# Moving the split of the second feed-forward weights into the next step, and taking two steps of a layer out of the loop

## The chip, the cores and the metric

The kernel runs on one core of a Trainium2 chip. The metric is the device time of one execution in microseconds; the median over timed runs stands for a kernel.

## The reference, cut to what matters

32 sequences of 128 tokens go through a four-layer transformer tower of width 256 with 16 heads and a feed-forward of 1024; a rotary attention block and a mixture of eight experts follow. Only the tower is touched by the change:

```
x = tok_emb[idx] + pos_emb[:t]
for l in range(4):
    h = layernorm(x, ln1_w[l], ln1_b[l])
    q, k, v = h @ wq[l], h @ wk[l], h @ wv[l]           # 16 heads of 16
    attn = softmax(where(causal, q k^T / 16, -inf))
    x = x + (attn @ v) @ w_proj[l] + b_proj[l]
    h2 = layernorm(x, ln2_w[l], ln2_b[l])
    x = x + relu(h2 @ w1[l] + b1[l]) @ w2[l] + b2[l]
x = x + rotary_attention(layernorm(x)); x = x + experts(layernorm(x))
```

Products keep float32 accuracy by a split of each operand into a 16-bit high part and a 16-bit remainder (hi and lo). For the weights this is done once per layer: hi is the scaled weight rounded to float16, lo is the scaled weight minus hi.

## The kernel before, in words

The 32 sequences form 8 groups of 4 (NG = 8). Work is a software pipeline over 42 steps: in step n, role A is the first part of attention of a group (layernorm, transposes, q and k products), role B the scores, softmax and value products of the group before (n-1), and role C the projection, second layernorm and feed-forward of the group n-2. A layer has 8 steps; steps 0 to 33 do the tower, later ones rotary attention. A step has 16 slots, and every engine runs its own list of work slot by slot, written out by hand in `step` of each engine's block; semaphores alone order the engines against each other. There is no planner.

In a slot PE does in this order: value products of A's group (slots 0 and 1, L785), one transposed score block for the softmax (`scores_t`, L756 and L757), the scores two slots ahead (L742, L745), a value product with the probabilities (L771, L772), then C's product of the slot; A's transposes stand at slots 4 and 5, its q and k products (L804) at 6 to 9. C's table gives context transposes at slots 2 and 3, projection (L826) at 4 and 5, transposes (L831) at 7, the first feed-forward product (L879) at 8 to 11 and the second (L888) at 12 to 15. DVE (VectorE) does the row maxima (L1082), the remainders (L1107, L1113, L1116, L1167, L1169), context scaling (L1087, L1090), residual sums (L1204), the layernorm statistics of C at slots 4 and 5 (L994, L998) and its normalising at slot 6 (L1004). ACT (ScalarE) does the shifts (L627), exponentials (L656) and the hi copies. POOL (GpSimd) does the remainder of the probabilities (L531), row sums and the inverse deviation.

At a change of layer two steps carry weight work, marked by the last argument of `step`: "a" (steps 0, 8, 16, 24: wq, wk, wv) and "c" (steps 1, 9, 17, 25: w_proj, w1, biases, w2). In a step "c" DVE does `prep_p` at slot 8, all of `prep_1` at slot 12 (hi of w1 in two instructions, L1036, then lo in two, L1008), and `prep_b` at slot 13. w1 and w2 are loaded into the same buffer `raw_f` (raw_1, raw_2). SyncE waits for the w1 split at the end of that step and then loads w2 (L418). After slot 15 ACT makes hi of w2 in one instruction (L683), and DVE waits for it and makes lo in one (`prep_2`, L1008). The next step's products with w2 stand at its slots 12 to 15.

`walk` calls `step` for each engine. Steps 0 and 1 are written out; then comes a hardware loop over three layers (l), which holds SyncE's loads of the next layer (`at_layer`), an inner hardware loop of three turns with two steps each, and two written-out steps ("a", "c"). The last layer has an inner loop of three turns of its own. So the inner loop's body ends at steps 3, 5 and 7 of the first layer (11, 13, 15, then 19, 21, 23, then 27, 29, 31 of the others), and the outer one's at steps 9, 17 and 25. A body's end is a jump back at steps 3 and 5 (and 11, 13, 19, 21, 27, 29) and at 9 and 17; at 7, 15, 23, 31 and 25 the loop is left.

Of the kernel before, what the change touches and what calls it, by code (L numbers as in the profile page):

```python
# [39 lines left out]
ALU = mybir.AluOpType  # L40
ACT = mybir.ActivationFunctionType
# [50 lines left out]
def tower_model_kernel(nc, ids, tok_emb, pos_emb, wq, wk, wv, w_proj, b_proj, ln1_w, ln1_b, ln2_w, ln2_b,  # L92
# [4 lines left out]
    def sb(name, shape, dt):  # L97
        return ctx.enter_context(nc.sbuf_tensor(name, shape, dt))
# [4 lines left out]
    def sem(name):  # L103
        return ctx.enter_context(nc.semaphore(name))
# [7 lines left out]
    half = sb("half", [P, GB], F32)  # L112
# [6 lines left out]
    raw_1 = raw_f[:, :].rearrange("p (k n) -> p k n", k=KD)  # L119
    raw_2 = raw_f[:, :].rearrange("p (k n) -> p k n", k=KF)  # L120
# [5 lines left out]
    w1s = sb("w1s", [P, 2, KD, FF], F16)  # L126
    w2s = sb("w2s", [P, 2, KF, D], F16)
# [7 lines left out]
    lnw16 = sb("lnw16", [P, 2, KD], F32)  # L135
# [75 lines left out]
    s_ld2 = sem("s_ld2")  # L211
# [4 lines left out]
    s_w1 = sem("s_w1")  # L216
    s_w2 = sem("s_w2")
    s_b1 = sem("s_b1")
    s_wh = sem("s_wh")
    s_w2h = sem("s_w2h")  # L220
# [13 lines left out]
    c_ready, c_hi, c_act, c_lo, c_free = sem("c_ready"), sem("c_hi"), sem("c_act"), sem("c_lo"), sem("c_free")  # L234
# [17 lines left out]
    def uc(n, rotary):  # L252
        return n * 4 + 12 * TOWER if rotary else n * 16
# [4 lines left out]
    def wait(eng, s, value):  # L258

        if not isinstance(value, int) or value > 0:  # L260
            eng.wait_ge(s, value)


    def walk(eng, step, at_layer=None, before_rotary=None):

        step(0, 0, 0, 0, 0, 0, "t", None, None, "a")  # L270
        step(1, 1, 1, 0, 0, 0, "t", "t", None, "c")
        with eng.Fori(0, L - 1) as l:
            if at_layer:
                at_layer(l)
            with eng.Fori(0, (NG - 2) // 2) as k:
                step(l * NG + k * 2 + 2, 0, k * 2 + 2, k * 2, l, l, "t", "t", "t", None)
                step(l * NG + k * 2 + 3, 1, k * 2 + 3, k * 2 + 1, l, l, "t", "t", "t", None)
            step(l * NG + NG, 0, 0, NG - 2, l + 1, l, "t", "t", "t", "a")
            step(l * NG + NG + 1, 1, 1, NG - 1, l + 1, l, "t", "t", "t", "c")
        if before_rotary:  # L280
            before_rotary()
        with eng.Fori(0, (NG - 2) // 2) as k:
            step(k * 2 + (TOWER - NG + 2), 0, k * 2 + 2, k * 2, L - 1, L - 1, "t", "t", "t", None)
            step(k * 2 + (TOWER - NG + 3), 1, k * 2 + 3, k * 2 + 1, L - 1, L - 1, "t", "t", "t", None)
        step(TOWER, 0, 0, NG - 2, L, L - 1, "r", "t", "t", "r")
        step(TOWER + 1, 1, 1, NG - 1, L, L - 1, "r", "r", "t", None)
        with eng.Fori(0, MB // GB // 2) as k:
            step(k * 2 + (TOWER + 2), 0, k * 2 + 2, k * 2, L, L, "r", "r", "e", None)
            step(k * 2 + (TOWER + 3), 1, k * 2 + 3, k * 2 + 1, L, L, "r", "r", "e", None)
        step(INST - 2, 0, NG - 2, NG - 4, L, L, "r", "r", "r", "w")  # L290
        step(INST - 1, 1, NG - 1, NG - 3, L, L, "r", "r", "r", "w")
        step(INST, 0, 0, NG - 2, L, L, None, "r", "r", "x")
        step(INST + 1, 1, 0, NG - 1, L, L, None, None, "r", None)
# [317 lines left out]
    def _(act):  # L611
        def split_hi(e, par, raw2=None):

            act.wait_ge(m_ld1, e * 16 + 16)
            nc.scalar.activation(e_w1s[par][:, 0], raw_1, ACT.Copy, scale=WS).then_inc(m_h1, 1)
            act.wait_ge(m_ld2, e * 16 + 16)
            nc.scalar.activation(e_w2s[par][:, 0], e_raw2 if raw2 is None else raw2, ACT.Copy, scale=WS).then_inc(m_h2, 1)

        def step(n, par, ga, gc, la, lc, A, B, C, prep):
            b, c = n - 1, n - 2  # L620
# [9 lines left out]
            for s in range(SLOTS):  # L630
                for k, kind, j in v_uses(B, s):
# [3 lines left out]
                                         scale=1.0 if B == "t" else WS).then_inc(a_hi, 1)  # L635
# [41 lines left out]

                if prep == "x" and s == X_SLOT:
                    split_hi(0, 0, e_raw2_0)
            if prep == "c":  # L680
                wait(act, c_ready, uc(c, False) + 16)
                act.wait_ge(s_ld2, la * 16 + 16)
                nc.scalar.activation(w2s[:, 0], raw_2, ACT.Copy, scale=WS).then_inc(s_w2h, 1)  # L683

        act.wait_ge(s_init, 2)
        walk(act, step)
# [37 lines left out]
    def _(pe):  # L724
        mm = nc.tensor.matmul

        def step(n, par, ga, gc, la, lc, A, B, C, prep):
# [111 lines left out]
            for s in range(SLOTS):  # L839
                if prep == "a" and s == PREP_A_SLOT:  # L840
                    bias_products_a(n, la)
                if prep == "c" and s == PREP_C_SLOT:
                    bias_products_c(n, la)
# [141 lines left out]
    def _(dve):  # L985
        V = nc.vector
# [20 lines left out]
        def split_lo(dst, raw, scale, hi):  # L1007
            return V.scalar_tensor_tensor(out=dst, in0=raw, scalar=scale, in1=hi, op0=ALU.mult, op1=ALU.subtract)  # L1008
# [17 lines left out]
        def prep_p(c, l):  # L1026
            dve.wait_ge(s_ldc, l * LOADS_C + LOADS_C)
            wait(dve, c_ready, uc(c, False) + 4)
            V.tensor_scalar(wp[:, 0], raw_p[:], WS, None, ALU.mult).then_inc(s_wh, 1)
            dve.wait_ge(s_wh, l * SPLITS + 3)  # L1030
            split_lo(wp[:, 1], raw_p[:], WS, wp[:, 0]).then_inc(s_wp, 1)

        def prep_1(c, l):
            wait(dve, c_ready, uc(c, False) + 14)
            for kt in range(KD):
                V.tensor_scalar(w1s[:, 0, kt, :], raw_1[:, kt, :], lnw16[:, 1, kt:kt + 1], None, ALU.mult).then_inc(s_wh, 1)  # L1036
            for kt in range(KD):
                dve.wait_ge(s_wh, l * SPLITS + 4 + kt)
                last = split_lo(w1s[:, 1, kt, :], raw_1[:, kt, :], lnw16[:, 1, kt:kt + 1], w1s[:, 0, kt, :])
            last.then_inc(s_w1, 1)  # L1040

        def prep_b(c, l):

# [8 lines left out]
            dve.wait_ge(s_b1, l + 1)  # L1052
            V.tensor_scalar(b1c[:], b1c[:], WS, None, ALU.mult).then_inc(s_bias_c, 1)

        def prep_2(c, l):
            dve.wait_ge(s_w2h, l + 1)
            split_lo(w2s[:, 1], raw_2, WS, w2s[:, 0]).then_inc(s_w2, 1)

        def split_lows(e, par, raw2=None):

# [14 lines left out]
        def step(n, par, ga, gc, la, lc, A, B, C, prep):  # L1075
            b, c = n - 1, n - 2
# [22 lines left out]
            for s in range(SLOTS):  # L1099
# [92 lines left out]
                if prep == "c" and s == 8:  # L1192
                    prep_p(c, la)
                if prep == "c" and s == PREP_C_SLOT + 1:
                    prep_1(c, la)
                if prep == "c" and s == PREP_C_SLOT + 2:
                    prep_b(c, la)
            if prep == "c":
                prep_2(c, la)

        def residual(bank, g, j, scale):

# [124 lines left out]
```

## Time and profile before

| what | value |
|---|---|
| median of 3 timed runs (lowest to highest) | 2712.24 us (2711.05 to 2712.44) |
| the profiled execution: its time, its span | 2708.1 us, 2706.3 us |
| PE matmul, PE weight load busy | 84%, 62% of the span |
| DVE, ACT, POOL busy | 71%, 62%, 47% |
| mean granted clock of PE | 0.953 of full speed |
| tower: start of step 1 to start of step 32 | about 65 to 1938 us |
| load of w1 or w2: size | 1024 KB |

The profile shows one execution. The 1.8 us between its time and its span lie before the first and after the last instruction. Steps are marked below by the second group of value products on PE (L785, slot 1): "step 9" in a view is the stretch from that mark of step 9 to the mark of step 10, so it holds slots 1 to 15 of step 9 and slot 0 of step 10.

### The profile page before, as it was taken

What the parts mean: (1) busy time and instruction counts of PE and PEld (TensorE: products, weight loads), DVE (VectorE), ACT (ScalarE), POOL (GpSimd) and SP (SyncE); (2) the same over time, 40 slices, a digit from 0 to 9 for tenths busy, and PEclk for the clock granted to TensorE, in tenths of its full rate; (3) what the DMA queues carried; (4) which work ended last, traced back from release to release, by engine and by line L of the source; (5) the groups of instructions that cost most, each with busy time, mean ns of one, the idle gap of its engine ahead of it and who ended that gap; (6) DMA issues with size and microseconds to landing.
All of it is one profiled execution on the core that took longest, in us unless ns stands there. A gap on an engine that the chain in (4) does not pass through costs nothing.

```text
span 2706.3 us, 66440 instructions
## 1 busy us (share of the span) xinstructions
PE 2269.2 (84%) x22224; PEld 1666.2 (62%) x22224; DVE 1918.8 (71%) x3691; ACT 1677.0 (62%) x4110; POOL 1278.1 (47%) x1533
## 2 busy tenths in 40 slices
PE   3788989988888999888899989888888666667996
PEld 1566667766666666666666666666655444455764
DVE  3777777777777777777777777677777666565653
ACT  0666766656666766666666656666655556567652
POOL 4454445444454444444554444445444334574443
PEclk8899999999999999999999999999999888789998
DMA  6322322223222323422222343222222234333441
GB/s 152 91 56 57 72 58 54 48 64 84 49 48 57 71 55 57 100 49 49 49 48 56 71 72 64 49 49 48 48 48 48 63 72 100 64 92 127 137 135 42
DMA packets 174596, 186.30 MB, mean 69 GB/s; under 512 B 38161, under 2 KB 146577, under 8 KB 174225
## 3 DMA queue, kind: packets, MB, share of 16 engines
q1 hardware_dynamic: 167056, 164.77, 28.1%
q0 software_dynamic: 7168, 16.92, 2.1%
q8 instruction: 192, 3.15, 0.5%
q14 instruction: 180, 1.47, 0.2%
HBM read 129.20 MB, written 52.43 MB: 67 GB/s over the span
## 4 chain that ended last, share of the span: by engine, by line
PE 51%; DVE 19%; issue 14%; DMA 6%; ACT 4%; POOL 4%; DVEq 1%; SPq 1%; ACTq 0%; POOLq 0%
PE ps_c L879 13%; PE ps_c L888 12%; PE ps_a L804 4%; DVE negm L1082 3%; PE ps_a L785 3%; DVE a_x L1004 3%; DMA out_dram<-ks,e_idx 3%; PE ps_s L742 3%; PE ps_s L745 3%; PE ps_st L757 3%; PE ps_st L756 3%; PE ps_c L826 2%; DVE x L1204 2%; DVE c_x L1004 1%; ACT shift L627 1%
## 5 line engine op out<-in xcount | busy, mean ns | idle before, releaser
L531 POOL TENSOR_TENSOR pr_lo<-pr 128x512 f16<-128x512 f32 x640 | 693.5, 1084 | 1104.2 <-ACT pr L656 1088.7
L627 ACT ACTIVATE shift<-mask_ts,negm 128x128 bf16<-128x128 bf16 x2560 | 812.2, 390 | 243.0 <-DVE negm L1082 242.2
L1082 DVE TENSOR_REDUCE negm<-ps_s 128x4 f32<-128x512 f32 x640 | 437.3, 684 | 266.2 <-PE ps_s L745 265.7
L656 ACT ACTIVATE pr<-ps_st 128x512 f32<-128x512 f32 x640 | 371.7, 581 | 106.1 <-PE ps_st L757 106.0
L756 PE MATMUL ps_st<-ident,shift 128*128 128x128 bf16 x2560 | 372.7, 226 | 75.5 <-ACT shift L627 75.5
L879 PE MATMUL ps_c<-c_xt,w1s 128*128 128x512 f16 x1728 | 402.3, 383 | 7.9 <-DVE act L1172 4.8
L757 PE MATMUL ps_st<-qs,ks 128*128 128x128 f16 x2560 | 372.7, 225 | 3.8 <-issue 3.6
L888 PE MATMUL ps_c<-w2s,hid 128*128 128x256 f16 x3072 | 356.2, 272 | 0.7 <-issue 0.3
L756 PEld LDWEIGHTS ps_st<-ident,shift 128*128 128x128 bf16 x2560 | 257.4, 101 | 124.1 <-ACT shift L627 88.4
L742 PE MATMUL ps_s<-mask_ts,ident 128*128 128x512 bf16 x640 | 255.6, 399 | 67.6 <-DMA ks<-stack_d 53.4
L888 PEld LDWEIGHTS ps_c<-w2s,hid 128*128 128x128 f16 x3072 | 290.6, 98 | 34.7 <-DVE hid L1176 0.5
L757 PEld LDWEIGHTS ps_st<-qs,ks 128*128 128x128 f16 x2560 | 259.3, 101 | 42.1 <-issue 6.2
L879 PEld LDWEIGHTS ps_c<-c_xt,w1s 128*128 128x128 f16 x1728 | 159.8, 98 | 184.3 <-issue 7.3
L745 PE MATMUL ps_s<-ks,qs 128*128 128x256 f16 x1280 | 255.9, 283 | 0.0
L1172 DVE TENSOR_SCALAR act<-ps_c,b1c 128x512 f32<-128x512 f32 x256 | 188.1, 747 | 87.3 <-ACT hid L676 87.3
L676 ACT ACTIVATE hid<-ps_c,b1c 128x512 f16<-128x512 f32 x256 | 175.7, 687 | 94.7 <-PE ps_c L879 88.3
L771 PE MATMUL ps_o<-vs,pr 128*128 128x33 f16 x2560 | 214.6, 179 | 23.1 <-DVE o_hl L1090 20.5
L804 PE MATMUL ps_a<-a_xt,wa 128*128 128x512 f16 x768 | 191.1, 386 | 43.3 <-DVE qk_hl L1116 38.5
L771 PEld LDWEIGHTS ps_o<-vs,pr 128*128 128x128 bf16 x2560 | 189.9, 98 | 40.1 <-issue 15.9
L772 PE MATMUL ps_o<-vs,pr_lo 128*128 128x33 f16 x2560 | 211.5, 178 | 0.0
L516 POOL TENSOR_TENSOR x<-x,row 128x256 f32 (+1 forms) x256 | 191.5, 748 | 0.0
L1204 DVE SCALAR_TENSOR_TENSOR x<-ps_c,x 128x512 f32 (+1 forms) x144 | 99.2, 689 | 121.9 <-PE ps_c L888 94.7
(133 smaller groups left out, 3733.3 us busy)
## 6 DMA issues: line engine op xcount, KB each, us to landing
stack_d<-qk_hl SPq DMA_DIRECT2D x80, 512.0 KB, 2.8
qs<-stack_d SPq DMA_DIRECT2D x160, 256.0 KB, 5.0
ks<-stack_d SPq DMA_DIRECT2D x320, 128.0 KB, 4.8
raw_f<-in_L_tok_w_dram SPq DMA_DIRECT2D x8, 1024.0 KB, 5.8
raw_f<-in_L_ffn_W_dram SPq DMA_DIRECT2D x8, 1024.0 KB, 5.4
pr<-in_L_ffn_W_dram SPq DMA_DIRECT2D x7, 1024.0 KB, 6.4
out_dram<-x SPq DMA_DIRECT2D x8, 512.0 KB, 6.9
tokens_d<-c_x SPq DMA_DIRECT2D x4, 512.0 KB, 6.2
```

The costliest lines, as they stand in the source:

```text
L531: nc.gpsimd.tensor_tensor(pr_lo[:, s % 4].rearrange("p h t -> p (h t)"), flat, hi_view(flat), ALU.subtract).then_inc(p_lo, 1)
L627: last = nc.scalar.activation(shift[:, u % 2, h, :], mask_ts[:, :], ACT.Identity, bias=negm[:, u % 4, h:h + 1])
L656: nc.scalar.activation(pr[:, s % 4], ps_st[s % 2][:], ACT.Exp, scale=SCORE).then_inc(p_exp, 1)
L742: mm(dst[:], ident16[:], mask_ts[:, :].unsqueeze(1).broadcast_to([P, 4, T]), start=True, stop=False)
L745: last = mm(dst[:, 2 * z:2 * z + 2, :], qs[:, pi, p, tok(bb)], ks[:, pi, p, :, tok(bb)], start=False, stop=z == 1)
L756: mm(dst[:, h, :], shift[:, u % 2, h, :], ident16[:], start=True, stop=False)
L757: last = mm(dst[:, h, :], ks[:, pb, p, h % 2, tok(bb)], qs[:, pb, p, tok(bb)], start=False, stop=True)
L771: mm(dst, hi_view(pr[:, u % 4, h, :]), v, start=True, stop=False)
L804: last = mm(ps_a[:, :], w, a_xt[:, kt, hx, :], start=z == 0, stop=z == len(terms) - 1)
L879: last = mm(bank[:, :], w[:, hw, kt, P * j:P * j + P], c_xt[:, kt, hx, :], start=z == 0, stop=z == len(terms) - 1)
L888: last = mm(bank[:, D * i:D * i + D], hid[:, hx, kt, T * bb:T * bb + T], w[:, hw, kt, :], start=z == 0, stop=z == len(terms) - 1)
L1082: V.tensor_reduce(negm[:, u % 4, :], ps_s[u % 2][:], AX_X, ALU.max, negate=True).then_inc(mx, 1)
```

## The change

In `walk`, the first two of the six plain steps of a layer are written out ahead of the inner loop, with the mark "2" on the first; the inner loop has two turns instead of three. SyncE's loads for the next layer (`at_layer`) and those for rotary attention (`before_rotary`) come after these two steps in its list. The lo part of w1 moves from slot 12 to slots 14 and 15, one instruction each. The split of w2 leaves the end of step "c": ACT makes hi in two halves at the end of slots 3 and 4 of the next step, DVE makes lo in two halves at the end of slots 5 and 6.

```diff
+PREP_2_SLOTS = (3, 4)
...
         with eng.Fori(0, L - 1) as l:
+            step(l * NG + 2, 0, 2, 0, l, l, "t", "t", "t", "2")
+            step(l * NG + 3, 1, 3, 1, l, l, "t", "t", "t", None)
             if at_layer:
                 at_layer(l)
-            with eng.Fori(0, (NG - 2) // 2) as k:
+            with eng.Fori(1, (NG - 2) // 2) as k:
...
+        step((TOWER - NG) + 2, 0, 2, 0, L - 1, L - 1, "t", "t", "t", "2")
+        step((TOWER - NG) + 3, 1, 3, 1, L - 1, L - 1, "t", "t", "t", None)
         if before_rotary:
             before_rotary()
-        with eng.Fori(0, (NG - 2) // 2) as k:
+        with eng.Fori(1, (NG - 2) // 2) as k:
...
ACT, in step:
+                if prep == "2" and s in PREP_2_SLOTS:
+                    half = PREP_2_SLOTS.index(s)
+                    if half == 0:
+                        act.wait_ge(s_ld2, la * 16 + 16)
+                    k = slice(KF // 2 * half, KF // 2 * half + KF // 2)
+                    nc.scalar.activation(w2s[:, 0, k, :], raw_2[:, k, :], ACT.Copy, scale=WS).then_inc(s_w2h, 1)
-            if prep == "c":
-                wait(act, c_ready, uc(c, False) + 16)
-                act.wait_ge(s_ld2, la * 16 + 16)
-                nc.scalar.activation(w2s[:, 0], raw_2, ACT.Copy, scale=WS).then_inc(s_w2h, 1)
...
DVE:
-        def prep_2(c, l):
-            dve.wait_ge(s_w2h, l + 1)
-            split_lo(w2s[:, 1], raw_2, WS, w2s[:, 0]).then_inc(s_w2, 1)
+        def prep_2(l, half):
+            dve.wait_ge(s_w2h, l * 2 + half + 1)
+            k = slice(KF // 2 * half, KF // 2 * half + KF // 2)
+            last = split_lo(w2s[:, 1, k, :], raw_2[:, k, :], WS, w2s[:, 0, k, :])
+            if half == 1:
+                last.then_inc(s_w2, 1)
...
                 if prep == "c" and s == PREP_C_SLOT + 1:
-                    prep_1(c, la)
+                    prep_1(c, la, None)
                 if prep == "c" and s == PREP_C_SLOT + 2:
                     prep_b(c, la)
-            if prep == "c":
-                prep_2(c, la)
+                if prep == "c" and s >= PREP_C_SLOT + 3:
+                    prep_1(c, la, s - PREP_C_SLOT - 3)
+                if prep == "2" and s - 2 in PREP_2_SLOTS:
+                    prep_2(la, PREP_2_SLOTS.index(s - 2))
```

`prep_1(c, l, None)` makes both hi parts of w1; `prep_1(c, l, low)` makes one lo part, and the second one tells SyncE that w1 is split.

## Rows read from the trace of the kernel before

**Rows 1.** Windows: steps 1, 3, 8, 9, 10, 11, 15, 19, 25, 27; columns in the first line.
```profile
core 0: us, PE busy (x) PEld busy (x) DVE busy (x) ACT busy (x) POOL busy (x), PEclk, DMA share, GB/s
69.53:126.00 56.47, 39.90 (x388) 30.55 (x389) 43.64 (x69) 34.82 (x92) 25.80 (x26) 0.85 0.34 76
185.20:245.33 60.13, 52.82 (x545) 39.05 (x545) 44.12 (x89) 40.11 (x103) 28.48 (x36) 1.00 0.27 55
...
545.52:614.89 69.37, 60.62 (x580) 44.76 (x581) 53.43 (x100) 41.87 (x104) 29.32 (x36) 0.95 0.30 63
614.89:673.21 58.32, 52.88 (x547) 39.16 (x545) 44.20 (x89) 39.25 (x101) 28.77 (x36) 1.00 0.42 97
673.21:734.33 61.12, 54.30 (x544) 39.99 (x545) 44.12 (x89) 39.78 (x102) 28.49 (x36) 0.97 0.27 54
...
911.50:969.30 57.80, 52.63 (x544) 39.20 (x545) 44.17 (x89) 39.61 (x102) 28.48 (x36) 1.00 0.28 56
...
1161.11:1222.43 61.32, 54.35 (x545) 39.90 (x546) 44.12 (x89) 40.07 (x103) 28.49 (x36) 0.97 0.27 54
1519.91:1589.50 69.59, 60.46 (x581) 45.15 (x581) 53.34 (x100) 42.25 (x104) 30.03 (x37) 0.95 0.28 62
...
1647.61:1707.23 59.62, 52.78 (x544) 39.09 (x544) 44.17 (x89) 39.60 (x102) 28.49 (x36) 1.00 0.28 56
482.37:545.52 63.15, 58.57 (x568) 44.30 (x569) 48.51 (x96) 39.73 (x102) 29.24 (x36) 0.95 0.27 51
```

**Rows 2.** Timeline of PE, start and duration in us, idle before and releaser in brackets.
```profile
730.27 0.39 PE L785 MATMUL ps_a<-wa,a_xt 128*128 128x256 f16 x2 [2.02 <-issue]
...
1584.32 0.27 PE L785 MATMUL ps_a<-wa,a_xt 128*128 128x256 f16 x1
...
969.30 0.28 PE L785 MATMUL ps_a<-wa,a_xt 128*128 128x256 f16 x1 [0.37 <-DVE vs L1107]
```

**Rows 3.** Timeline of PE around the ends of steps 1, 9 and 25.
```profile
116.89 0.19 PE L771 MATMUL ps_o<-vs,pr 128*128 128x33 f16 x1 [4.18 <-DVE o_hl L1090]
...
126.00 0.28 PE L785 MATMUL ps_a<-wa,a_xt 128*128 128x256 f16 x1 [2.26 <-DVE vs L1107]
...
601.77 0.18 PE L771 MATMUL ps_o<-vs,pr 128*128 128x33 f16 x1 [1.53 <-DVE o_hl L1090]
...
610.72 2.37 PE L785 MATMUL ps_a<-wa,a_xt 128*128 128x256 f16 x12 [2.26 <-issue]
...
1589.50 0.28 PE L785 MATMUL ps_a<-wa,a_xt 128*128 128x256 f16 x1 [2.63 <-DVE vs L1107]
```

**Rows 4.** Timeline of ACT and DVE at the end of step 9.
```profile
605.67 0.69 DVE L1082 TENSOR_REDUCE negm<-ps_s 128x4 f32<-128x512 f32 x1 [2.01 <-PE ps_s L745]
...
608.58 1.91 ACT L683 ACTIVATE w2s<-raw_f 128x2048 f16<-128x2048 f32 x1 [2.74 <-PE ps_c L888]
613.12 0.62 ACT L634 ACTIVATE vs<-ps_a 128x512 f16<-128x512 f32 x1 [2.64 <-PE ps_a L785]
...
610.52 2.29 DVE L1008 SCALAR_TENSOR_TENSOR w2s<-raw_f,w2s 128x2048 f16<-128x2048 f32 x1 [1.33 <-ACT w2s L683]
```

**Rows 5.** Timeline of DVE in slots 6 and 7 of step 10, and PE after it.
```profile
634.94 2.09 DVE L1004 TENSOR_SCALAR c_x<-x,c_mv,c_rs 128x256 f32 x4 [0.21 <-POOL c_rs L506]
636.96 0.74 DVE L1116 SCALAR_TENSOR_TENSOR qk_hl<-ps_a,bqk,qk_hl 128x512 f16<-128x512 f32 x1
...
638.02 1.46 PE L804 MATMUL ps_a<-a_xt,wa 128*128 128x512 f16 x6
```

**Rows 6.** Remainders on DVE: those of w1 (min/median/max ns), one of w_proj; POOL beside one.
```profile
L1008 DVE SCALAR_TENSOR_TENSOR w1s<-raw_f,lnw,w1s x8: 1270/1666/2083, 112.3 to 1575.2; 128x1024 f16<-128x1024 f32 x8
...
576.33 0.69 DVE L1008 SCALAR_TENSOR_TENSOR wp<-raw_p,wp 128x512 f16<-128x512 f32 x1
...
597.13 1.04 POOL L531 TENSOR_TENSOR pr_lo<-pr 128x512 f16<-128x512 f32 x1 [0.43 <-ACT pr L656]
```

**Rows 7.** Loads into raw_f: from issue to landing.
```profile
DMA to landing us min/median/max: 4.8/5.5/8.8
```

More of the change, by code:

```diff
@@ L279, in walk @@
             step(l * NG + NG + 1, 1, 1, NG - 1, l + 1, l, "t", "t", "t", "c")
+        step((TOWER - NG) + 2, 0, 2, 0, L - 1, L - 1, "t", "t", "t", "2")
+        step((TOWER - NG) + 3, 1, 3, 1, L - 1, L - 1, "t", "t", "t", None)
         if before_rotary:
             before_rotary()
-        with eng.Fori(0, (NG - 2) // 2) as k:
-            step(k * 2 + (TOWER - NG + 2), 0, k * 2 + 2, k * 2, L - 1, L - 1, "t", "t", "t", None)
-            step(k * 2 + (TOWER - NG + 3), 1, k * 2 + 3, k * 2 + 1, L - 1, L - 1, "t", "t", "t", None)
+        with eng.Fori(1, (NG - 2) // 2) as k:
+            step((TOWER - NG) + k * 2 + 2, 0, k * 2 + 2, k * 2, L - 1, L - 1, "t", "t", "t", None)
+            step((TOWER - NG) + k * 2 + 3, 1, k * 2 + 3, k * 2 + 1, L - 1, L - 1, "t", "t", "t", None)
         step(TOWER, 0, 0, NG - 2, L, L - 1, "r", "t", "t", "r")
@@ L1031, in prep_p, with prep_1 @@
             split_lo(wp[:, 1], raw_p[:], WS, wp[:, 0]).then_inc(s_wp, 1)
-        def prep_1(c, l):
+        def prep_1(c, l, low):
             wait(dve, c_ready, uc(c, False) + 14)
[L1035 to L1040, printed above, removed]
+            if low is None:
+                for kt in range(KD):
+                    V.tensor_scalar(w1s[:, 0, kt, :], raw_1[:, kt, :], lnw16[:, 1, kt:kt + 1], None, ALU.mult).then_inc(s_wh, 1)
+                return
+            dve.wait_ge(s_wh, l * SPLITS + 4 + low)
+            last = split_lo(w1s[:, 1, low, :], raw_1[:, low, :], lnw16[:, 1, low:low + 1], w1s[:, 0, low, :])
+            if low == KD - 1:
+                last.then_inc(s_w1, 1)
         def prep_b(c, l):
```

## The prediction

> **What bounds the kernel now.** I read the page's busy shares first (PE 84%, DVE 71%), then windows of one step each, then timelines of PE, ACT and DVE at the changes of layer. A plain step inside the tower takes 57.80 us, of which PE is busy 52.63 and DVE 44.17 [rows 1]. The rest of PE's idle time stands in the first half of a step, where C's layernorm and A's remainders run one after another on DVE; from slot 8 on PE has nothing to wait for. So a DVE stall in slots 3 to 7 reaches PE and is not made up, while DVE has room in slots 13 to 15 (idle 2.01 us before the maxima at 605.67 in step 9, [rows 4]).
>
> Three kinds of step are longer. Steps 3, 11 and 27, after which an engine jumps back in the inner loop, take 60.13, 61.12 and 59.62 [rows 1]; step 19 is as long as step 11 (61.32, [rows 1]). At the jump PE stands idle for 2.02 us with no releaser but "issue" [rows 2], and in the two 61 us windows the granted clock is 0.97 instead of 1.00. The step after a jump takes 58.32, 0.5 over the plain one. Steps "c" take 69.37 (step 9) and 69.59 (step 25) [rows 1]. Step 8 takes 63.15; nothing of it changes.
>
> **The change part by part, against the profiled time of 2708.1 us.**
>
> (1) Jumps. The inner loop has two turns, so one jump per layer goes: after steps 3, 11, 19 and 27. What is saved at them is 60.13 + 61.12 + 61.32 + 59.62 − 4 × 57.80 = 11.0, and 4 × 0.5 = 2.1 in the steps behind them: 13.1 in all. The outer jump behind steps 9 and 17 stays, as do four inner ones. Written-out steps and the entry to a loop cost nothing by the trace: at 1584.32 PE leaves the outer loop, enters the last inner one and starts its products with no idle time [rows 2]. Bounds: the four idle times alone, the shortest taken for all (1.8 from 59.62 − 57.80), 7; the sum above, 13.1. I take 12.5.
>
> The Trainium skill, "Runtime: NRT & Kernel Launch", section "Instruction fetch mechanics", says that prefetch is purely sequential and that a taken branch out of the current window waits for a fetch. By that rule the saving is the whole of (1), and the trace agrees at both kinds of boundary (2.02 us at a jump, none at 1584.32).
>
> (2) Spreading w1's split. In step 9 the two hi and two lo instructions sit in one block, contexts come late, and PE idles 1.53 us before L771 [rows 3]. With only the hi parts there, PE does not wait. The lo parts (1.27 to 2.08 us each, [rows 6]) fall at slots 14 and 15, the first into DVE's idle 2.01, the second behind the last residual sum. Saving 1.53 each at steps 9, 17 and 25; at step 1, which has no role C and where the idle time is 4.18, about 2.9, since DVE is nearer the path there and each lo part keeps part of its price.
>
> (3) Taking w2's split away from the step's end. At step 9 this is worth nothing: ACT makes hi at 608.58 for 1.91, DVE lo at 610.52 for 2.29, done at 612.81, while PE's own idle time of 2.26 at the outer jump holds ACT's next work back to 613.12 [rows 3, 4]. The same at step 17. At steps 1 and 25 there is no jump and PE waits for DVE 2.26 and 2.63 us [rows 3] against 0.37 in a plain step [rows 2]: 1.9 and 2.3, less 0.2 at step 25 for the lo part of w1 that now stands there. Savings of (2) and (3): 4.8 + 1.5 + 1.5 + 3.6 = 11.4. If the outer jump did not cover it, another 2 at each of steps 9 and 17 would come on top.
>
> (4) Putting w2's split into slots 3 to 6 of steps 2, 10, 18 and 26. Half a hi is about 1.0 us on ACT (1.91 / 2 and a little). Half a lo is 1024 columns; from 2.29 for 2048 and 0.69 for 512 [rows 4, 6] a line gives 1.22. ACT's halves shift A's transposed high parts by 1.0; DVE then catches up to within 0.3 by slot 5, because it was waiting for PE there. DVE's first half stands ahead of the q remainder, its second behind normalise and ahead of the next q remainder at 636.96. Following DVE down the list, that remainder moves to 639.6, PE's k product, which must follow it, from 638.02 to 640.4 [rows 5], and from there PE has no slack. So 2.5 per layer, and 0.2 for PE's clock, since the wait before the q product grows to about the length of the idle times in the windows with a mean clock of 0.97 [rows 1, 2]: 2.7 × 4 = 10.8 lost. Lower bound 1.0 each (DVE's gaps of 0.2 and the like swallow the ACT part, and one half is hidden): 4. Upper bound: both lo parts at 2.08, ACT's 2.06 in series, so 6.2 each: 25.
>
> On the upper end bears the Trainium skill, "SBUF — State Buffer", section "Who interferes with whom": a DVE instruction with two SBUF inputs and a POOL one that reads SBUF block each other for the whole instruction. Before, the split ran while POOL stood idle; at slots 5 and 6 POOL is at work. The trace has that effect for w1's remainders: 2083 ns with POOL's L531 beside it at 597.13, 1270 without [rows 6]. By the rule (4) would cost up to 0.8 more per half, 6.5 in all. I take none of it, since normalise at 634.94 pays such a collision already (2.09) and the two would only change places.
>
> (5) Loads. SyncE's load of w2 waits for w1's split, now at the end of slot 15. It lands 4.8 to 8.8 us later [rows 7]; ACT wants it at the end of slot 3; slot 6's normalise stands 20 us behind the mark of slot 1 (634.94 − 614.89, [rows 1, 5]), so 4 us per slot, and slot 3 ends some 12 us behind that mark. The loads for the next layer go out two steps later and are wanted five steps after that, near 290 us. The steps that follow on SyncE's queue wait for remainders of slot 5 and later. PE wants w2 at slot 12, five slots after it is split. Zero; if w2's load came late, ACT would stall for the difference, at most about 1 in step 2.
>
> Sum: −12.5 − 11.4 + 10.8 = −13.1, so the profiled execution would take 2695.0. The median before is 4.1 above the profiled time; the same 13.1 off 2712.2 gives 2699.1.
>
> **The rivals.** (A) The jumps' cost stays: engines that got through the written-out steps faster wait at the loop's entry or at the first remaining jump, and (1) gives nothing. Then −11.4 + 10.8 = −0.6: 2711.6. For it: the idle time is "issue", whose cause the profile does not name. Against: 1584.32, and the plain length of steps 7 and 15. (B) The split lands in DVE's free time: (4) costs 4 and the sum is −19.9: 2692.3. For it: DVE is busy only 44 of 58 us. Against: those idle times stand in slots 8 to 15. (C) Slower: the inserted split is paid in series on ACT and DVE, with POOL's collisions and with PE's clock at half for some us after each longer wait. (1) to (3) bring 23.9, so it decides from 6.0 per layer. At 6.2 plus 1.2 of clock, 7.4, the sum is +5.7: 2717.9. For it: step 8, whose added DVE work in slot 2 costs 5.4 of step time (63.15 − 57.80) at 4.3 us more of DVE's busy time (48.51 − 44.17, [rows 1]). Against: the step's later parts are ordered so that PE only meets the last of the delays. (D) The change does what it says, but part of w1's lo in slots 14 and 15 holds the next step back by 1 each: 2703.
>
> **How the numbers follow.** My forecast 0.55, (B) 0.17, (D) 0.13, (A) 0.10, (C) 0.05. This kernel's runs tell 0.2%, 5.4 us, from no change. (A) is within it, (C) mostly slower; of the forecast and (D) some 0.04 falls within it too. So faster 0.83, same 0.13, slower 0.04. The range leaves out (C), most of (A) and the far end of (B): 2689 to 2709.
>
> **What would show it.** Steps 3, 11, 19 and 27 at 57.8 with no "issue" idle time behind them; steps 4, 12 and 20 at 57.8. No wait of L771 for L1090 in steps 9, 17 and 25; step 9 at 67.8 and step 25 at 66.0. The outer jump's idle time as before. Steps 2, 10, 18 and 26 longer by 2.5 to 2.9, with PE waiting before L804 for L1116. It is wrong if step 10 grows by over 4 (the collisions), if idle time marked "issue" shows at written-out steps, or if ACT's half waits for the load.

## The result and the profile after

The changed kernel takes 2687.56 us, the median of 5 runs (2683.23 to 2694.85); the kernel before takes 2711.32 over its 5 runs (2708.0 to 2712.44). The ratio is 0.9917, with a 95% interval of 0.9899 to 0.9936. In a second set on another occasion it was 2682.93 against 2708.83, ratio 0.9904 (0.9888 to 0.9921). The forecast was 2699.1 with a range of 2689 to 2709: faster was right, the size was not. 13.1 us were forecast off the profiled time, and the two profiled executions differ by 20.5 (2708.1 and 2687.56), the medians by 23.8. The result lies just below the range.

Windows of the changed kernel come first, over the tower (from the mark of step 1 to that of step 32) and over single steps: 1, 2, 9, 10, 11, 25. The columns are those of [rows 1].

```profile
70.66:1919.39 1848.73, 1665.91 (x16888) 1239.55 (x16889) 1407.31 (x2767) 1227.93 (x3098) 892.73 (x1105) 0.98 0.30 61
...
70.66:119.86 49.20, 37.68 (x388) 28.63 (x389) 40.31 (x68) 32.72 (x91) 26.90 (x25) 0.86 0.32 66
119.86:180.50 60.64, 54.46 (x544) 39.73 (x545) 46.52 (x91) 40.91 (x102) 29.55 (x36) 0.97 0.34 71
...
535.71:602.76 67.05, 58.82 (x581) 43.87 (x581) 50.97 (x99) 40.40 (x103) 29.34 (x36) 0.97 0.28 59
602.76:662.85 60.09, 53.18 (x550) 39.02 (x547) 46.38 (x91) 40.64 (x102) 29.62 (x36) 1.00 0.30 61
662.85:720.50 57.65, 52.51 (x544) 39.21 (x545) 44.17 (x89) 39.58 (x102) 28.50 (x36) 1.00 0.46 98
...
1502.91:1568.54 65.63, 60.27 (x580) 45.08 (x581) 51.02 (x99) 39.69 (x102) 29.33 (x36) 0.95 0.25 50
```

The reader is to hold these against [rows 1]: step 1 from 56.47 to 49.20, step 9 from 69.37 to 67.05, step 10 from 58.32 to 60.09, step 11 from 61.12 to 57.65, step 25 from 69.59 to 65.63. In the tower of the kernel before the same stretch is

```profile
69.53:1940.77 1871.24, 1674.48 (x16889) 1242.44 (x16889) 1408.90 (x2763) 1228.95 (x3094) 887.05 (x1105) 0.98 0.29 61
```

so the tower gains 22.5 us, and all of the change is in it. PE's busy time falls by 8.6 us, from 1674.48 to 1665.91, although its matmuls are the same: more of them run at the higher clock level, 2.4 instead of 1.2 GHz. Those 8.6 us can't be taken for a share of the 22.5, since a step can hold slower matmuls and be no longer. Step 15 took 57.80 us with PE busy for 52.63 before [rows 1], and now

```profile
899.44:957.23 57.79, 54.02 (x544) 40.50 (x545) 44.16 (x89) 39.59 (x102) 28.49 (x36) 0.97 0.29 56
```

What lies before step 1 and after step 32 is the same work; it differs from execution to execution by some us either way (in this one 1.1 and 0.9 longer, in the second profile of the changed kernel 2.4 shorter and 0.1 longer). Those few us belong to no part of the change.

PE's timeline at the places of [rows 3] and [rows 5]:

```profile
119.86 0.50 PE L792 MATMUL ps_a<-wa,a_xt 128*128 128x256 f16 x3 [0.83 <-DVE vs L1119]
...
599.12 1.48 PE L792 MATMUL ps_a<-wa,a_xt 128*128 128x256 f16 x12 [2.18 <-issue]
602.11 0.39 PE L749 MATMUL ps_s<-mask_ts,ident 128*128 128x512 bf16 x1 [1.06 <-issue]
...
623.24 1.47 PE L811 MATMUL ps_a<-a_xt,wa 128*128 128x512 f16 x6 [2.18 <-DVE qk_hl L1128]
627.66 0.82 PE L811 MATMUL ps_a<-a_xt,wa 128*128 128x512 f16 x3 [0.70 <-DVE qk_hl L1128]
...
1568.54 0.72 PE L792 MATMUL ps_a<-wa,a_xt 128*128 128x256 f16 x5 [0.37 <-DVE vs L1119]
```

The waits of 4.18, 1.53 and 2.63 us are gone or small. The outer jump's idle time is still there behind step 9 (2.18 and a second one of 1.06), but the products behind it take 1.48 us, where they took 2.37 before [rows 3]: here the clock did not fall behind the jump. The removed stall need not be the reason. The kernel with only the loops changed (e1, below) still waits 1.53 us ahead of this jump, and its clock stays up behind it as well:

```profile
605.21 1.48 PE L790 MATMUL ps_a<-wa,a_xt 128*128 128x256 f16 x12 [1.60 <-issue]
```

One idle time marked issue stands in a step that is written out, step 1:

```profile
113.47 0.58 PE L749 MATMUL ps_s<-mask_ts,ident 128*128 128x512 bf16 x1 [1.67 <-issue]
```

The prediction named this as a sign of being wrong. It is there in the second profile too (1.35), not in e7 and e8, whose step 1 is the same; what PE waits for there is not shown.

In step 10 of the changed kernel PE now waits 2.18 and 0.70 us for the q remainders on DVE. There the moved split stands:

```profile
621.30 1.22 DVE L1015 SCALAR_TENSOR_TENSOR w2s<-raw_f,w2s 128x1024 f16<-128x1024 f32 x1
622.44 0.74 DVE L1128 SCALAR_TENSOR_TENSOR qk_hl<-ps_a,bqk,qk_hl 128x512 f16<-128x512 f32 x1
623.71 2.10 DVE L1011 TENSOR_SCALAR c_x<-x,c_mv,c_rs 128x256 f32<-128x256 f32 x4
625.73 1.21 DVE L1015 SCALAR_TENSOR_TENSOR w2s<-raw_f,w2s 128x1024 f16<-128x1024 f32 x1
626.86 0.74 DVE L1128 SCALAR_TENSOR_TENSOR qk_hl<-ps_a,bqk,qk_hl 128x512 f16<-128x512 f32 x1
```

The table sets the steps' durations side by side, each worked out as the distance of two marks, in us. "Loops only" and the two columns after it are experiments below. Each column is one execution. Executions of the same code differ by up to 4 us in step 1, by some 2 in step 9, and by 0.1 in most plain steps.

| steps | before | after | loops only | loops, w2 moved | straight |
|---|---|---|---|---|---|
| 1 | 56.5 | 49.2 | 57.1 | 53.2 | 51.2 |
| 9 / 17 / 25 | 69.4 / 69.7 / 69.6 | 67.1 / 67.0 / 65.6 | 70.8 / 69.1 / 69.9 | 71.0 / 68.2 / 65.7 | 62.2 / 63.9 / 63.9 |
| 2 | 59.2 | 60.6 | 58.8 | 60.1 | 59.6 |
| 10 / 18 / 26 | 58.3 / 58.3 / 58.1 | 60.1 / 60.1 / 59.6 | 58.2 / 58.2 / 57.7 | 61.4 / 60.6 / 59.6 | 60.1 / 60.1 / 60.1 |
| 3 / 11 / 19 / 27 | 60.1 / 61.1 / 61.3 / 59.6 | 57.7 / 57.7 / 57.7 / 57.5 | 57.8 / 57.8 / 57.8 / 57.5 | 57.7 / 57.7 / 57.7 / 57.5 | 57.5 / 57.5 / 57.6 / 57.5 |
| 5 / 13 / 21 / 29 | 61.4 / 60.6 / 60.2 / 59.7 | 60.8 / 62.0 / 60.9 / 60.1 | 60.5 / 60.6 / 60.7 / 59.8 | 61.0 / 61.0 / 60.9 / 60.2 | 57.5 / 57.5 / 57.5 / 57.5 |
| tower | 1871.2 | 1848.7 | 1855.9 | 1858.1 | 1819.8 |

### The profile page after: what moved, and what is told of

The parts are those of the page before. It is cut to its first block, busy times and chain, and to the rows that moved or that the text cites. A ratio compares the mean times of both kernels' runs of the same rounds, so it can differ in the third digit from the quotient of the medians.

```text
span 2685.7 us, 65980 instructions
## 1 busy us (share of the span) xinstructions
PE 2260.2 (84%) x22224; PEld 1664.8 (62%) x22224; DVE 1916.8 (71%) x3695; ACT 1675.8 (62%) x4114; POOL 1283.9 (48%) x1533
## 4 chain that ended last, share of the span: by engine, by line
PE 53%; DVE 19%; issue 12%; ACT 6%; DMA 5%; POOL 2%; DVEq 1%; SPq 1%; ACTq 0%; POOLq 0%
PE ps_c L886 13%; PE ps_c L895 13%; PE ps_a L811 4%; PE ps_a L792 3%; DVE negm L1094 3%; DVE a_x L1011 3%; PE ps_s L749 3%; PE ps_s L752 3%; PE ps_st L763 3%; PE ps_st L764 3%; DMA out_dram<-ks,e_idx 2%; PE ps_c L833 2%; ACT shift L632 2%; DVE x L1218 2%; DVE raw_f L1136 2%
## 5 line engine op out<-in xcount | busy, mean ns | idle before, releaser
L521 POOL TENSOR_TENSOR x<-x,row 128x256 f32<-128x256 f32 (+1 forms) x256 | 191.5, 748 | 0.0
L1218 DVE SCALAR_TENSOR_TENSOR x<-ps_c,x 128x512 f32<-128x512 f32 (+1 forms) x144 | 99.2, 689 | 119.4 <-PE ps_c L895 97.7
```

## The experiments

**Loops only (e1).** The kernel before with the new `walk`; both splits stay in step "c".

```diff
-            with eng.Fori(0, (NG - 2) // 2) as k:
+            step(l * NG + 2, ...); step(l * NG + 3, ...)     # written out
+            with eng.Fori(1, (NG - 2) // 2) as k:
```

> Only the loops change: two steps of a layer are written out, the splits of w1 and w2 stay where they were before. Theory: the jumps behind steps 3, 11, 19 and 27 go and nothing takes their place. By the windows before, 11.0 at these four steps and about 1.5 to 2 in the steps behind them: 13 us faster in all, each of the four steps at 57.7 to 57.9. The end of step 9 stays as before (69.4), step 25 at 69.6. Rival 1: the loops carry more than the windows show (the changed kernel gained 20.5 in its profile where 13.1 was forecast): then this kernel is 18 or more faster. Rival 2: the idle time at the jumps only moves: 0 to 3 faster.

Measured: 2692.72 us against 2707.58, ratio 0.9948 (0.9931 to 0.9965); the medians are 14.9 apart. Steps 3, 11, 19 and 27 take 57.8, 57.8, 57.8 and 57.5, together 11.2 less than before. So these written-out steps carry no stall of their own, and the jumps are worth what the windows said (13 expected in all). Step 9, whose work is the same, takes 70.8 for 69.4. In its tower (1855.93 for 1871.24, 15.3 less) PE's busy time is 8.6 lower, but only 4.2 of that lies in the steps that lost a jump and in those behind them, which gain 12.7: the clock makes about a third of what these jumps cost. Its windows of the tower and of steps 3, 9 and 11:

```profile
67.82:1923.75 1855.93, 1665.92 (x16889) 1238.79 (x16889) 1408.12 (x2763) 1228.25 (x3094) 887.64 (x1105) 0.98 0.30 61
...
183.78:241.62 57.84, 52.61 (x544) 39.18 (x545) 44.24 (x89) 39.57 (x102) 28.68 (x36) 1.00 0.44 97
538.68:609.49 70.81, 60.96 (x581) 44.81 (x581) 53.38 (x100) 42.34 (x104) 29.70 (x37) 0.95 0.27 62
667.67:725.50 57.83, 52.60 (x544) 39.20 (x545) 44.23 (x89) 39.57 (x102) 28.68 (x36) 1.00 0.44 97
```

Step 11 had a mean granted clock of 0.97 before [rows 1] and has 1.00 here. A jump costs its idle time and, at some jumps, a stretch at 1.2 instead of 2.4 GHz behind it.

**Loops and w2's move (e2).** The changed kernel with w1's split back in one block at slot 12.

```diff
-                if prep == "c" and s >= PREP_C_SLOT + 3:
-                    prep_1(c, la, s - PREP_C_SLOT - 3)
+                    prep_1(c, la)                  # hi and lo, both at slot 12
```

> The loops change and w2's split moves to slots 3 to 6 of the next step; w1's split stays in one block at slot 12. Theory: against the kernel with only the loops changed, steps 9 and 17 don't move (the outer jump covers w2's split there), step 25 gains 2.3, step 1 gains 2, and steps 2, 10, 18, 26 lose 1.4 to 1.8 each as in the changed kernel: about 2 slower than the loops alone, 11 faster than before. The idle time of 1.53 before the value product of slot 14 stays in steps 9, 17 and 25, and that of about 4 in step 1. Rival: w2's split at the end of steps 9 and 17 was on the path too, and these steps gain 2 each: 15 faster than before.

Measured: 2690.13 against 2707.58, ratio 0.9937 (0.9912 to 0.9961), 17.5 faster where 11 was expected; its tower is 2.1 longer than that of the loops alone, about as expected. Against the loops alone, step 1 gains 4.0 (2 expected) and step 25 gains 4.2 (2.3 expected), while steps 9 and 17 come out 0.2 longer and 0.9 shorter. That fits a cover by the outer jump, which e9 below tests. The idle time at step 25's end falls from 2.64 to 0.37; the other 2 us are the clock, whose mean in step 25 rises from 0.95 to 0.97:

```profile
1507.79:1573.47 65.68, 58.78 (x581) 44.09 (x581) 51.09 (x99) 39.61 (x102) 29.32 (x36) 0.97 0.30 65
```

But the clock differs well ahead of the wait that went. From 38 to 50 us into step 25, a stretch in which PE is never idle, e1, e2 and the changed kernel show:

```profile
1543.23:1555.23 12.00, 12.00 (x90) 8.87 (x89) 4.68 (x9) 3.88 (x11) 2.17 (x3) 0.72 0.54 64
1545.79:1557.79 12.00, 12.00 (x104) 9.12 (x104) 6.32 (x12) 4.55 (x12) 3.31 (x5) 0.86 0.53 60
1540.91:1552.91 12.00, 12.00 (x89) 8.55 (x89) 4.67 (x9) 3.87 (x11) 2.17 (x3) 0.72 0.53 60
```

The removed wait stood at the step's end, 67 us in, so it can't have caused this. And the changed kernel, with the wait of slot 14 gone as well but the clock low for longer, needs the same 65.6 us.

Steps 2, 10, 18 and 26 pay 1.3 to 3.2 more than in the loops-only kernel, where 1.4 to 1.8 was expected; the mean clock in steps 10 and 18 is 0.97. The 1.53 us wait of slot 14 stays in steps 9, 17 and 25, as expected; that of step 1 is 2.38, where about 4 was expected.

**Loops and w1's spread (e3).** The changed kernel with w2's split back at the end of step "c".

```diff
-                if prep == "2" and s in PREP_2_SLOTS:   # ACT, two halves in the next step
+            if prep == "c":                             # ACT, whole, behind slot 15
+                act.wait_ge(s_ld2, la * 16 + 16)
+                nc.scalar.activation(w2s[:, 0], raw_2, ACT.Copy, scale=WS).then_inc(s_w2h, 1)
```

> The loops change and w1's lo parts move to slots 14 and 15; w2's split stays at the end of the same step. Theory: the move of w2 is what makes the move of w1 possible. w1 and w2 share a buffer, so w2's load can go out only behind the lo part of slot 15, and ACT at the step's end waits 5 to 6 us for it to land before it splits and goes on. PE is 1.5 earlier in steps 9, 17 and 25 but then waits: these steps come out 3 to 6 longer than before, step 1 about 2 longer, in all some 13 slower than the loops alone, near the time of the kernel before. Rival: the load is fast enough or covered by the outer jump, and the kernel is about 8 faster than the loops alone (21 faster than before).

Measured: 2716.17 against 2707.58, ratio 1.003 (1.0018 to 1.0043): 23 us slower than the loops alone, where 13 was expected. The cause is the one named. SyncE issues w2's load at 605.92, and the end of step 9 looks so on ACT and PE:

```profile
613.88 1.91 ACT L688 ACTIVATE w2s<-raw_f 128x2048 f16<-128x2048 f32 x1 [12.78 <-DMA raw_f<-in_L_tok_w_dram]
...
619.73 1.03 PE L790 MATMUL ps_a<-wa,a_xt 128*128 128x256 f16 x4 [9.81 <-DVE vs L1114]
```

8 us pass from the issue to ACT's start, PE idles 9.81, and step 9 takes 79.22 at a mean clock of 0.90. Steps 1, 9, 17 and 25 together are 20.6 longer than with the loops alone. So w1's spread is only possible because w2's split left the step: the two parts of the change can't be priced one by one and added.

**The halves four slots later (e4).**

```diff
-PREP_2_SLOTS = (3, 4)
+PREP_2_SLOTS = (7, 8)
```

> The changed kernel with the halves of w2's split four slots later: ACT at slots 7 and 8, DVE at slots 9 and 10. Theory: from slot 8 on PE has work without a gap and DVE has idle time, so the split that costs 1.4 to 1.8 per layer at slots 3 to 6 costs 0 to 0.5 there: steps 2, 10, 18 and 26 at 58.3 and the kernel 5 to 6 faster than the changed one, 28 faster than before. Rival: ACT and DVE stand in PE's way there too, since the first feed-forward product of each slot needs its bank emptied by both; then each step pays 2 to 4 and the kernel is 2 to 8 slower than the changed one.

Measured: 2692.26 against 2707.58, ratio 0.9935 (0.9915 to 0.9955). The theory fell and the rival holds: steps 10, 18 and 26 take 61.9, 61.9 and 61.3, 1.7 to 1.8 more than in the changed kernel. PE and DVE in slots 9 to 12 of step 10:

```profile
640.39 2.76 PE L886 MATMUL ps_c<-c_xt,w1s 128*128 128x512 f16 x12 [1.35 <-DVE act L1184]
645.40 0.19 PE L778 MATMUL ps_o<-vs,pr 128*128 128x33 f16 x1 [1.37 <-DVE o_hl L1102]
...
637.01 2.06 DVE L1015 SCALAR_TENSOR_TENSOR w2s<-raw_f,w2s 128x1024 f16<-128x1024 f32 x1
642.12 2.06 DVE L1015 SCALAR_TENSOR_TENSOR w2s<-raw_f,w2s 128x1024 f16<-128x1024 f32 x1
...
636.74 1.25 POOL L536 TENSOR_TENSOR pr_lo<-pr 128x512 f16<-128x512 f32 x1 [1.30 <-ACT pr L661]
641.54 1.55 POOL L536 TENSOR_TENSOR pr_lo<-pr 128x512 f16<-128x512 f32 x1 [3.55 <-ACT pr L661]
```

Each half lo takes 2.06 here, with POOL's subtraction beside it, and 1.22 at slots 5 and 6. The next block of DVE work there empties the banks for PE's next product, which waits at once. The Trainium skill, "SBUF — State Buffer", section "Who interferes with whom", says that a DVE instruction with two SBUF inputs and a GpSimd one that reads SBUF block each other; this trace agrees, with 0.84 us per half.

**More and less of DVE's share (e7), of ACT's share (e8).** Layers 0 to 2 carry one more instruction of 512 columns ahead of each half, on DVE in e7 and on ACT in e8; in layer 3 that engine's halves shrink to 8 columns, so that its part of w2 is not made anew there. Of each of these two kernels there is one execution.

```diff
+            if isinstance(l, int):                      # layer 3
+                last = split_lo(w2s[:, 1, 4 * half, 0:8], ...)
+            else:
+                split_lo(scratch, raw_2[:, 4 * half:4 * half + 2, :], WS, ...)
                 last = split_lo(w2s[:, 1, k, :], raw_2[:, k, :], WS, w2s[:, 0, k, :])
```

> The changed kernel, with DVE's share of the moved split enlarged in layers 0 to 2 and taken away in layer 3. Layers 0 to 2: each half lo at slots 5 and 6 is preceded by one more remainder of 512 columns (about 0.7 us) into memory that nobody reads. Layer 3: both halves write 8 columns only, so w2's lo part there is not made anew. Theory: what is put on DVE at slots 5 and 6 reaches PE nearly whole: steps 10 and 18 grow from 60.09 by 1.3 to 1.5, and step 26 falls from 59.63 by 1.5 to 1.8, to 58.0. Rival: the price is ACT's; then steps 10 and 18 grow by under 0.5 and step 26 stays above 59.2.

> The changed kernel, with ACT's share of the moved split enlarged in layers 0 to 2 and taken away in layer 3. Layers 0 to 2: each half hi at slots 3 and 4 is preceded by one more copy of 512 columns (about 0.6 us) into memory that nobody reads. Layer 3: both halves write 8 columns only, so w2's hi part there is not made anew. Theory: ACT's part is hidden, because DVE, not ACT, sets PE's start in slots 4 to 7: steps 10 and 18 grow by 0 to 0.4 and step 26 falls by 0 to 0.3. Rival: ACT's work delays A's transposed parts and with them everything: steps 10 and 18 grow by 1.2, step 26 falls by 1.5.

Measured, first the removal. Step 26 falls from 59.63 to 57.99 without DVE's share (1.6, as expected) and to 59.13 without ACT's (0.5, where at most 0.3 was expected). With more work, step 10 shows PE's waits

```profile
630.35 1.47 PE L813 MATMUL ps_a<-a_xt,wa 128*128 128x512 f16 x6 [2.78 <-DVE qk_hl L1134]
635.09 1.47 PE L813 MATMUL ps_a<-a_xt,wa 128*128 128x512 f16 x6 [1.28 <-DVE qk_hl L1134]
```

for DVE's extra work: 2.78 and 1.28 for 2.18 and 0.70. The k product starts 25.82 us behind its mark where it started 24.90 behind, and the step grows by the same 0.9 (61.02): of the 1.4 us put in, 0.9 arrives, less than the 1.3 to 1.5 expected. Step 2 grows more, by 2.6 (63.19), at a mean clock of 0.92. For ACT's extra work (e8):

```profile
623.29 0.66 PE L809 MATMUL ps_a<-cst,a_x 128*128 128x128 f32 x4 [0.40 <-DVE a_xt L1131]
626.88 1.47 PE L817 MATMUL ps_a<-a_xt,wa 128*128 128x512 f16 x6 [0.54 <-DVE a_xt L1131]
631.60 1.47 PE L817 MATMUL ps_a<-a_xt,wa 128*128 128x512 f16 x6 [2.18 <-DVE qk_hl L1134]
```

The waits for the q remainders are as in the changed kernel, and new ones of 0.40 and 0.54 stand earlier, behind A's transposed parts; the step grows by 0.8, over the 0.4 of the theory and under the 1.2 of the rival. ACT's share is mostly hidden, but its cover is nearly used up: of more, two thirds are paid, as with DVE. By the removal in step 26, DVE's halves are about three quarters of the 1.4 to 1.9 that the moved split costs a step.

**All tower steps written out (e5), with the old places of the splits (e9), with the halves one slot earlier (e10).**

```diff
-        with eng.Fori(0, L - 1) as l:
+        for l in range(L - 1):
-            with eng.Fori(1, (NG - 2) // 2) as k:
+            for k in range(1, (NG - 2) // 2):
```

> The changed kernel with all 32 tower steps written out: neither the loop over layers nor the inner loop is left up to step 32; the later loops stay. Theory: the idle time marked issue belongs to the jump alone. Then steps 5, 13, 21 and 29 fall from 60.1 to 62.0 to 57.8 (11.5 us in all), their followers lose about 1.5, and steps 9 and 17 lose the 2.1 and about 1.1 of idle time at the outer jump, 3 each: 18 to 20 us faster than the changed kernel, about 2668. No idle time marked issue above 0.6 us is left between steps 2 and 32. Rival: engines wait for instructions at written-out steps once there are more of them, or the jump's price moves: less than 8 gained.

Measured: 2656.37 against 2708.83, ratio 0.9807 (0.979 to 0.9825): 26.6 faster than the changed kernel of the same set, 52.5 faster than the one before, where 18 to 20 and about 2668 us were expected. No idle time marked issue above 0.6 us is left in the tower. Steps 5, 13, 21 and 29 take 57.5, steps 9 and 17 62.2 and 63.9. The surprise is that a plain step also falls, from 57.79 to 57.50, though there was no jump in it; with constants in place of loop counters the waits' values need no arithmetic. The changed kernel shows the same: step 27, whose layer is a constant, takes 57.49, and steps 3, 11 and 19, whose layer is the counter of the outer loop, take 57.65. Twelve such steps, by 0.3 to 0.4 each, make some 4 us. The window of step 5 and that of step 9:

```profile
294.93:352.42 57.49, 52.47 (x544) 39.27 (x545) 43.97 (x89) 39.60 (x102) 28.49 (x36) 1.00 0.27 56
530.16:592.39 62.23, 57.01 (x580) 43.59 (x580) 50.82 (x99) 39.73 (x102) 29.32 (x36) 1.00 0.25 52
```

> All 32 tower steps written out as in the straight version, but w1's split in one block at slot 12 and w2's whole split at the end of the step, as in the kernel before. Theory: in the looped kernels the outer jump hides w2's split at the ends of steps 9 and 17; without a jump it is on the path there as at step 25. Then PE waits for DVE 2.6 us at the end of all three (steps 9, 17 and 25 all at 67.5 to 70), steps 10, 18, 26 and 2 take 57.5 to 58.0 apart from step 2, and the change of splits is worth 9 to 13 us here (this kernel at about 2667) where it was worth about 7 in the tower of the looped one. Rival: DVE's work at the step's end is hidden for another reason, steps 9 and 17 stay near 64 to 65, and the moved splits are worth under 4 (this kernel at 2660 or less).

Measured: 2665.97 against 2708.32, ratio 0.984 (0.9823 to 0.9857), 9.6 us slower than the straight kernel. Its steps 9, 17 and 25 take 67.7, 67.8 and 67.7, and the end of step 9 shows both of the old waits:

```profile
589.48 0.18 PE L776 MATMUL ps_o<-vs,pr 128*128 128x33 f16 x1 [1.53 <-DVE o_hl L1095]
601.10 1.14 PE L790 MATMUL ps_a<-wa,a_xt 128*128 128x256 f16 x6 [2.55 <-DVE vs L1112]
```

In the kernel before, step 25 alone of these three has the second wait (2.63, [rows 3]); without a jump behind steps 9 and 17 it stands there too. That is the cover named in the prediction, taken away.

These kernels also tell a wait from the clock. Step 25 in the straight kernel (e5), here (e9), and in e10, where its work is that of e5:

```profile
1477.40:1541.29 63.89, 58.56 (x580) 44.52 (x581) 51.66 (x99) 39.72 (x102) 28.82 (x36) 0.97 0.26 51
...
1485.39:1553.09 67.70, 58.76 (x581) 44.12 (x581) 53.10 (x100) 42.23 (x104) 30.09 (x37) 0.97 0.30 64
...
1484.93:1550.52 65.59, 60.25 (x580) 45.16 (x580) 51.69 (x99) 39.72 (x102) 28.78 (x36) 0.95 0.25 50
```

At the same mean clock the two waits cost 3.8 us, about their length (1.53, and 2.55 less the 0.37 that stays). The clock alone, with the same waits, makes 1.7.

> The straight version with the halves of w2's split one slot earlier: ACT at the end of slots 2 and 3, DVE at the end of slots 4 and 5. Theory: the price is that of DVE's second half, which stands ahead of a q remainder that PE waits for; one slot earlier it stands ahead of the first q remainder, both halves fall before normalise, and DVE's idle 0.7 and 0.5 us of slot 4 take in a part of the first: steps 10, 18 and 26 at 58.8 to 59.8 instead of 60.06, the kernel 1 to 5 faster than the straight one. Rival: the halves delay C's statistics and normalise and with them more of PE: these steps at 60.5 to 62, the kernel 2 to 8 slower.

Measured: 2663.65 against 2708.32, ratio 0.9825 (0.9806 to 0.9844), 7 us slower than the straight kernel. The rival holds for steps 10 and 26 (61.5 and 61.4), while step 18 is as it was (60.1): PE waits 1.35 us for A's transposed part and still 2.14 for the q remainder. In step 18 the mean clock is 1.00 where the straight kernel has 0.97, so its 1.5 us of added idle time are offset by 1.4 less of busy time. A part of the 7 us is not the halves' place: with the same work, steps 1, 9 and 25 are 2.0, 3.3 and 1.7 longer, at lower mean clocks than in the straight kernel.

**The changed kernel again (e6).**

> The changed kernel once more, beside the others on one chip. Theory: 20 to 24 us faster than before, tower (step 1 to step 32) 1848 to 1852 us, the steps without weight work or jump at 57.6 to 57.9 to within 0.1. Rival: part of the difference to the forecast of 13 is the chance of one execution; then this one is 13 to 17 faster in its profile.

Measured: 2682.93 against 2708.83. Its tower is 1848.7, as in the first profile, to 0.1 us. That is closer than its steps are: step 18 takes 61.3 for 60.1, and step 14 57.9 for 59.1; the other steps without weight work or jump agree within 0.1. Both sets of timed runs show a gain of 24 to 26 us, so the larger gain is no accident of one execution. How it divides among the steps is less firm, as the next section shows.

The straight kernel (e5) beats both kernels, by 1.9% and about 1.0%.

## Why the prediction was wrong in its size, point by point

Summed over the steps of the first profile, against the kernel before:

| part | forecast | measured |
|---|---|---|
| (1) steps 3, 11, 19, 27 and those behind them | −12.5 | −11.8 and −1.5 |
| (2) and (3) steps 1, 9, 17, 25 | −11.4 | −16.2 |
| (4) steps 2, 10, 18, 26 | +10.8 | +6.5 |
| all other tower steps | 0 | +0.4 |
| tower | −13.1 | −22.5 (rounded parts) |

(1) Jumps: the mechanism and its size held, and e1 shows them by themselves. Rival (A), that the idle time returns at the loop's entry or at the next jump, is out. What the prediction quoted from the Trainium skill ("Runtime: NRT & Kernel Launch", "Instruction fetch mechanics") agrees with e5, where every tower jump is gone and the issue idle time with it. That a fetch is what PE waits for, no row names, but the queues that the profile calls "instruction" are busy at the jumps. The six us around the end of step 3 have, before (239 to 245) and after the change (232 to 238):

```profile
q8 instruction: 2, 0.03, 1.9%
q14 instruction: 3, 0.02, 1.5%
...
q8 instruction: 1, 0.02, 1.3%
```

Over the tower these queues move 307 packets before, 268 after, 220 in e5.

(2) and (3) is the first term that failed, by 4.8 us. The waits to go were read rightly (1.53, 4.18, 2.26 and 2.63 are gone or down to 0.83 and 0.37), and so was the cover by the outer jump (e2, e9). Their price as idle time held too. What was missing is PE's clock: the prediction put it at nothing in these two terms, though it is in its (1) through the whole windows and in its (4) with 0.2. The table splits what steps 1, 9, 17 and 25 gain into PE's idle and busy time, in us, for the five executions in which these steps have the same code (e4, e7 and e8 change only what stands behind them):

| execution | in all | idle time | busy time |
|---|---|---|---|
| forecast | −11.4 | −11.4 | 0 |
| changed kernel | −16.2 | −10.3 | −6.0 |
| changed kernel again (e6) | −16.0 | −10.2 | −5.8 |
| e4 | −13.6 | −10.2 | −3.5 |
| e7 | −9.4 | −10.9 | +1.5 |
| e8 | −9.0 | −8.9 | 0.0 |

The idle time falls by nearly what was forecast in every one. The busy time, for the same matmuls, does not: it is the clock, and it differs between executions of the same code by 7.5 us, more than the miss. Step 1 has most of it; here are the second profile and e7:

```profile
67.11:116.61 49.50, 36.98 (x388) 28.24 (x389) 41.23 (x68) 33.16 (x91) 26.62 (x26) 0.90 0.33 65
69.79:122.95 53.16, 40.37 (x389) 31.45 (x389) 41.18 (x68) 33.12 (x91) 26.04 (x26) 0.84 0.31 61
```

At step 1 the prediction's discount of the 4.18 for the lo parts was near: 4.8 was forecast, and the idle time falls by 5.0 in the first profile and by 3.7 to 4.0 in the other four. How much of the better clock belongs to the change is open. The kernel before has one profile here. Its timed runs lie 23.8 and 25.9 above the changed kernel's, more than the jumps, this idle time and (4) add up to (−13.3 − 10.3 + 6.5 = −17.1), so a part of it seems to stay; no run isolates it.

The first lo part at slot 14 and the second behind the residual sum, where rival (D) saw a loss of 1 per step, cost nothing visible at steps 9, 17 and 25: DVE's row at 597.59 ends 0.25 us before PE's next products begin, behind the jump, and at step 25 the wait is the 0.37 of a plain step. At step 1 PE's wait is 0.83, and 1.43 in the second profile.

```profile
592.28 1.27 DVE L1015 SCALAR_TENSOR_TENSOR w1s<-raw_f,lnw,w1s 128x1024 f16<-128x1024 f32 x1
...
597.59 1.28 DVE L1015 SCALAR_TENSOR_TENSOR w1s<-raw_f,lnw,w1s 128x1024 f16<-128x1024 f32 x1
```

(4) is the second term that failed, by 4.3. The chain was the one described: DVE's halves ahead of the q remainders, PE's k product late. I put the k product 2.4 later; it is 1.8 later (627.66 is 24.90 behind its mark, 638.02 was 23.13 [rows 5]). The half lo took 1.22, as worked out, so its length is not the error. The first q remainder moved by 1.2, which is one half, where the forecast adds 0.3 that ACT's part leaves behind; the second moved by 2.0 and not 2.6 (626.86 is 24.10 behind its mark, 636.96 was 22.07). DVE's own small waits took ACT's delay in. These stood ahead of a residual sum and the statistics in step 10, and are gone after the change:

```profile
627.73 0.69 DVE L1204 SCALAR_TENSOR_TENSOR x<-ps_c,x 128x512 f32 x1 [0.68 <-PE ps_c L826]
628.89 0.75 DVE L994 BATCH_NORM_STATS2 c_st<-x 128x6 f32 x2 [0.47 <-DVE x L1204]
```

From the k product on the step kept the delay whole, as forecast: 60.1 for 58.3. The 0.2 for the clock did not come in step 10, where it is 1.00. The upper bound of POOL's collisions did not come true at slots 5 and 6, where each half took 1.22, and did at slots 9 and 10 (e4, 2.06); which slot the work is put in decided it, and the order of POOL's list there was not in the sum. At slot 5 it was POOL that paid: its first step of the inverse deviation (L509, L504 before, 128x4) takes 1.05 beside the half lo and took 0.19 before, and DVE had other work until it was done.

(5) Loads: no wait for w2's load is seen in slots 3 and 4, so zero was right. Its cover is shown by e3, where it is missing and the kernel is 23 us slower than with the loops alone.

Both misses point the same way, and the range was too narrow for that: its lower end allowed the low bound of (4) but left (2) and (3) as if they were exact, and gave the clock no spread, though the changed kernel's own timed runs lie between 2683 and 2695. Rival (B), the split in DVE's free time, had 2692.3; the result lies below even that because of (2) and (3).

## What to carry to other kernels

Price a wait by its length, and give PE's clock a term of its own with a range: read the mean granted clock of a step in several executions of the same code before you put a difference in busy time down to the change. Compare whole steps only at the same clock, as step 25 in e5 and e9. Before putting work into an engine's idle time, ask what stands right behind it on that engine and who waits for that, and what the neighbour on the shared port does in that slot: the same split cost 1.8 us a step at one place and 3.7 at another that looked freer (61.9 against 58.2). Where a buffer is shared by two weights, moving the first's last reader moves the second's load, so the two splits had to move together.

## What the runs showed of the hardware

A jump back costs PE more than the gap of about 2 us in front of its first product: behind many jumps a second gap marked issue of 0.7 to 1.5 us follows within about 3 us (1.06 at 602.11 in the changed kernel), and the clock falls behind some (the products behind step 9's took 2.37 us before and 1.48 after). With everything, a step with an inner jump takes 59.6 to 62.0 where the same step without one takes 57.5 to 57.8. The clock can also fall in a stretch in which PE is never idle (0.72 in the 12 us of step 25 above), and whether it does so for longer or shorter differs between executions. Steps whose waits are on constants take 57.50 instead of 57.79. That this is the cost of the register arithmetic was not tried by itself.
